# Causal attention in a two-layer transformer kernel: the diagonal mask of both score passes added by half-array matmuls, the row maxima carried by DMA

**Trace summary.** How to read it: one execution, slowest core, us unless ns; L and a number is a source line. 1 busy time by engine, 2 the same in 40 slices (tenths; PEclk the granted TensorE clock), 3 DMA queues, 4 the chain that set the end, 5 groups by cost and what they waited for, 6 DMA issues and landing times. The chain is left out here.

```text
span 4855.2 us, 86408 instructions
## 1 busy us (share of the span) xinstructions
PE 3971.0 (82%) x33337; PEld 1646.2 (34%) x33338; DVE 3275.9 (67%) x6028; ACT 2686.7 (55%) x3336; POOL 593.7 (12%) x534
## 2 busy tenths in 40 slices
PE   6599999999998987885648699999999998733991
PEld 4223233233232345453324132323323332232661
DVE  3588898898888813652114888888889888651224
ACT  2277777777786832101114478777787786611220
POOL 0200000000000002005641100000000000134005
PEclk8799999999999965886768799999999999956995
DMA  2301011011010000105653101101101100041223
GB/s 101 67 1 14 1 15 14 2 14 15 1 14 1 1 1 27 45 18 135 144 125 89 47 2 14 15 2 14 15 1 15 14 2 1 1 152 58 63 65 112
DMA packets 133487, 174.59 MB, mean 36 GB/s; under 512 B 19651, under 2 KB 120181, under 8 KB 129810
## 3 DMA queue, kind: packets, MB, share of 16 engines
q1 hardware_dynamic: 114706, 137.30, 11.1%
q0 software_dynamic: 18432, 32.42, 3.2%
HBM read 106.65 MB, written 66.19 MB: 36 GB/s over the span
## 5 line engine op out<-in xcount | busy, mean ns | idle before, releaser
L729 ACT ACTIVATE prob_a<-ring_a 128x1024 f32<-128x1024 f32 (+3 forms) x2304 | 2159.7, 952 | 606.9 <-PE ring_a L659 331.8
L759 DVE TENSOR_REDUCE block_max_a<-ring_a 128x2 f32<-128x1024 f32 x1792 | 2133.1, 1221 | 254.8 <-PE ring_a L644 233.0
L683 PE MATMUL acc_a<-prob_a,v_head_a 128*32 128x256 f32 x17920 | 1408.1, 381 | 15.4 <-ACT acc_sb_a L741 15.2
L644 PE MATMUL ring_a<-k_stack_a,q_stack_a 50*128 50x512 f16 (+3 forms) x4608 | 873.6, 377 | 265.9 <-ACT prob_a L729 134.1
L659 PE MATMUL ring_a<-q_stack_a,k_stack_a 50*128 50x512 f16 (+3 forms) x4608 | 855.5, 371 | 8.5 <-DVE block_max_a L759 3.1
L764 DVE CUSTOM_DVE_ANT_0 masked_a<-ring_a,mask 128x128 f32<-128x128 f32 (+3 forms) x1024 | 458.6, 487 | 176.6 <-PE ring_a L644 175.6
L683 PEld LDWEIGHTS acc_a<-prob_a,v_head_a 128*32 128x32 f32 x17920 | 374.1, 108 | 568.7 <-issue 515.5
L659 PEld LDWEIGHTS ring_a<-q_stack_a,k_stack_a 50*128 50x128 f16 x4608 | 218.8, 93 | 833.4 <-issue 450.6
L644 PEld LDWEIGHTS ring_a<-k_stack_a,q_stack_a 50*128 50x128 f16 x4608 | 222.7, 93 | 679.5 <-ACT prob_a L729 401.6
L602 POOL MEMSET q_stack_a<- 2x4096 f16 x32 | 112.1, 3504 | 2238.9 <-PE ring_a L663 2237.9
L736 ACT ACTIVATE q_stack_a<-aux_a 2x512 f16<-2x512 f32 x256 | 150.9, 590 | 199.8 <-PE aux_a L695 193.4
(11 more groups left out here) (251 smaller groups left out, 3202.0 us busy)
## 6 DMA issues: line engine op xcount, KB each, us to landing
re_wu<-in_L_up SPq DMA_DIRECT2D x64, 256.0 KB, 2.8
q_stack_a<-q_parts SPq DMA_DIRECT2D x96, 128.0 KB, 6.9
k_stack_a<-k_parts SPq DMA_DIRECT2D x96, 128.0 KB, 7.2
queue<-fn_nil SPq DMA_DIRECT2D x9, 1024.0 KB, 10.8
fe_x_in<-queue SPq DMA_DIRECT2D x72, 128.0 KB, 2.0
results<-fe_y_sb SPq DMA_DIRECT2D x72, 128.0 KB, 1.7
q_parts<-part SPq DMA_DIRECT2D x32, 256.0 KB, 2.1
k_parts<-part SPq DMA_DIRECT2D x32, 256.0 KB, 2.1
```

What stands on the lines that cost most here:

```text
L644: last = nc.tensor.matmul(ring[:, place["T", m], h, 0:width], q_stack[p][rows, j * CH + t * P:j * CH + (t + 1) * P], k_stack[p][rows, u * ...
L683: last = nc.tensor.matmul(acc[rows, tiles[0] * P:2 * P], v_head[:, i % 2, h, u * TPC + t, :], weights, start=first, stop=final, skip_group ...
L729: nc.scalar.activation(prob[:, m % RING, :, c0:CH], ring[:, place["S", m], :, c0:CH], ACT.Exp, scale=1.0 / SCORE).then_inc(exp_done, 1)
L759: nc.vector.tensor_reduce(best, ring[:, place["T", m], :, :], AX.X, ALU.max).then_inc(top_taken, 1)
```

**Old kernel.**

| What | Before |
|---|---|
| median of 3 runs | 4867.06 us (4864.73 to 4871.22) |
| the profiled execution | 4856.96 us, span 4855.2 us |
| TensorE matmul (PE) busy | 3971.0 us, 82% of the span |
| VectorE (DVE) busy | 3275.9 us, 67% |
| ScalarE (ACT) busy | 2686.7 us, 55% |
| 600 to 1000 us (attention of layer 0), busy of 400 us | PE 377.72, DVE 355.10, ACT 312.52, clock 1.00 |

**Reference program.**

```python
# layer 0 (layer 1: the same with other weights, its mask also lower-triangular)
scores = jnp.einsum('bhki,bhqi->bhkq', k, q) / math.sqrt(HS)      # HS = 16
mask = jnp.arange(n)[:, None] <= jnp.arange(n)[None, :]          # n = 4096
scores = jnp.where(mask, scores, jnp.float32(NEG_INF))
prob = jax.nn.softmax(scores, axis=2)
combined = jnp.einsum('bhkq,bhkl->bhql', prob, v)
```

**Modification.** The mask of the maximum pass is added by matmuls of half the array (64 rows, one half for each head, 64 columns each), and VectorE takes one plain maximum over both heads. In pass S the two full-array mask matmuls become four of half the array. The row maxima are turned by a VectorE transpose of 32x32 blocks, stored to DRAM by four DMAs and loaded into the query stack by two; the small matmuls and ScalarE's two copies are gone. The rows of the maximum move behind the others in the stack (rows 48 and 49), so that pass T uses 48 rows and needs no zeros there. `AHEAD` is 10 in place of 6.

```diff
-STACK = [(0, 0, 0), (HS, 1, 0), (2 * HS + PARTS, 0, 1)]
-TOP_ROW = 2 * HS
+STACK = [(0, 0, 0), (HS, 1, 0), (2 * HS, 0, 1)]
+TOP_ROW = 3 * HS
-AHEAD = 6
+AHEAD = 10
+QUAD = 32
...
-                due += [(clock + 1, "B", chunk[t]), (clock + 2, "C", chunk[t]), (clock + 4, "N", chunk[t])]
+                due += [(clock + 1 + n, kind, chunk[t]) for n, kind in enumerate("BCDN")]
...
+                def neg_rows(c):
+
+                    i, j, u, t = units[ends[c]]
+                    sp.wait_ge(neg_turned_ready, c + 1)
+                    past(sp, neg_rows_set[c % 2], c // 2 * NEG_ROWS)
+                    for r in range(2 * PARTS):
+                        sp.dma_start(e.neg_rows[c % 2, r].rearrange("(t a r) -> a t r", t=TPC, a=P // QUAD), neg_turned[r:P:QUAD, c % 2, :, :]).then_inc(neg_stored, 16)
+                    sp.wait_ge(neg_stored, (c + 1) * 2 * PARTS * 16)
+                    for h in range(2):
+                        rows = slice(h * HALF + TOP_ROW, h * HALF + TOP_ROW + PARTS)
+                        sp.dma_start(q_stack[i % 2][rows, j * CH:(j + 1) * CH], e.neg_rows[c % 2, h * PARTS:(h + 1) * PARTS]).then_inc(neg_rows_set[c % 2], 16)
+
...
                     for h in range(2):
-                        rows = slice(h * HALF, h * HALF + SR)
+                        rows = slice(h * HALF, h * HALF + TOP_ROW)
...
+                    if u == j:
+                        for w in range(2):
+                            for h in range(2):
+                                rows, to = slice(h * HALF, (h + 1) * HALF), slice(t * P + w * HALF, t * P + (w + 1) * HALF)
+                                last = nc.tensor.matmul(ring[:, place["T", m], h, to], e.half_later[rows, w, :],
+                                                        e.half_ident[rows, w, w * HALF:(w + 1) * HALF], start=False, stop=w == 1)
                     last.then_inc(top_ready, 1)
...
                     if u == j:
-                        for h in range(2):
-                            last = nc.tensor.matmul(ring[:, place["S", m], h, c0:c0 + P], e.ident_b[:, :], e.later[:, :], start=False, stop=True)
+                        for w in range(2):
+                            for h in range(2):
+                                rows = slice(h * HALF, (h + 1) * HALF)
+                                last = nc.tensor.matmul(ring[:, place["S", m], h, c0:c0 + (w + 1) * HALF], e.half_ident[rows, w, :],
+                                                        e.half_later[rows, w, 0:(w + 1) * HALF], start=False, stop=w == 1)
                     last.then_inc(scores_ready, 1)
...
-                    for t in range(TPC):
-                        for h in range(2):
-                            row = h * HALF + TOP_ROW
-                            last = nc.tensor.matmul(aux[row:row + PARTS, t * P:(t + 1) * P], neg_part[:, t, h, :], e.ident_h[:, :],
-                                                    start=True, stop=True)
-                    last.then_inc(neg_rows_ready, 1)
...
-                        nc.scalar.activation(q_stack[i % 2][rows, j * CH:(j + 1) * CH], aux[rows, :], ACT.Copy).then_inc(neg_rows_set, 1)
...
-                    if u < j:
-                        nc.vector.tensor_reduce(best, ring[:, place["T", m], :, :], AX.X, ALU.max).then_inc(top_taken, 1)
-                    else:
-                        width = P * (t + 1)
-                        past(dve, top_taken, m - 1)
-                        for h in range(2):
-                            last = nc.vector.tensor_tensor_reduce(masked[:, t % 2, h, 0:width], ring[:, place["T", m], h, 0:width], e.mask[:, CH - width:CH],
-                                                                  1.0, 2 * MASKED, ALU.add, ALU.max, best[:, h, :])
-                        last.then_inc(top_taken, 1)
+                    width = P * (t + 1) if u == j else CH
+                    nc.vector.tensor_reduce(best, ring[:, place["T", m], :, 0:width], AX.X, ALU.max).then_inc(top_taken, 1)
...
+                def turn_neg(c):
+                    dve.wait_ge(second_neg, c + 1)
+                    if c >= 2:
+
+                        dve.wait_ge(neg_stored, (c - 1) * 2 * PARTS * 16)
+                    nc.vector.transpose(neg_turned[:, c % 2, :, :], neg_part[:, :, :]).then_inc(neg_turned_ready, 1)
```

More of the change, by code:

```diff
@@ L105, in setup @@
         guard = sb("guard", [P, 2, D])
+        upper = sb("upper", [P, 2, 2, P], BF16)
         rows = ctx.enter_context(nc.psum_tensor("rows", [P, 10, D], F32))
@@ L137, in _ @@
                 nc.gpsimd.memset(e.ident[:, :], 0.0).then_inc(pool_step, 1)
-                nc.gpsimd.memset(e.mask[:, :], 0.0).then_inc(pool_step, 1)
                 nc.gpsimd.memset(e.ones[:, :], 1.0).then_inc(pool_step, 1)
-                nc.gpsimd.memset(e.later[:, :], 0.0).then_inc(pool_step, 1)
-                pool.wait_ge(pool_step, 4)
+                nc.gpsimd.memset(e.half_ident[:, :, :], 0.0).then_inc(pool_step, 1)
+                nc.gpsimd.memset(e.half_later[:, :, :], 0.0).then_inc(pool_step, 1)
@@ L142, in _ @@
+                nc.gpsimd.memset(upper[:, :, :, :], 0.0).then_inc(pool_step, 1)
+                pool.wait_ge(pool_step, 5)
                 nc.gpsimd.affine_select(out=e.ident[:, :], in_=e.ident[:, :], compare_op=ALU.not_equal, fill=1.0,
                                         base=0, pattern=[[-1, P]], channel_multiplier=1).then_inc(const_made, 1)
-                nc.gpsimd.affine_select(out=e.mask[:, CH - P:CH], in_=e.mask[:, CH - P:CH], compare_op=ALU.is_ge, fill=MASKED,
-                                        base=0, pattern=[[-1, P]], channel_multiplier=1).then_inc(const_made, 1)
@@ L148, in _ @@
[L148 to L152, removed]
+                for w in range(2):
+                    for half, ident, later in ((0, e.half_ident[:, w, :], e.half_later[:, w, :]), (1, upper[:, 0, w, :], upper[:, 1, w, :])):
+                        first = (w - half) * HALF
+                        nc.gpsimd.affine_select(out=ident, in_=ident, compare_op=ALU.not_equal, fill=1.0,
+                                                base=first, pattern=[[-1, P]], channel_multiplier=1).then_inc(const_made, 1)
+                        nc.gpsimd.affine_select(out=later, in_=later, compare_op=ALU.is_ge, fill=MASKED,
+                                                base=-first, pattern=[[1, P]], channel_multiplier=-1).then_inc(const_made, 1)
@@ L154, in _ @@
+                pool.wait_ge(const_made, 9)
+                nc.gpsimd.tensor_copy(e.half_ident[HALF:P, :, :], upper[HALF:P, 0, :, :]).then_inc(const_made, 1)
+                nc.gpsimd.tensor_copy(e.half_later[HALF:P, :, :], upper[HALF:P, 1, :, :]).then_inc(const_made, 1)
             @block.scalar
@@ L169, in _ @@
                 dve.wait_ge(silu_done, 1)
-                dve.wait_ge(pool_step, 4)
+                dve.wait_ge(pool_step, 5)
                 for l in range(2):
@@ L539, in attention @@
         acc_sb = sb("acc_sb", [P, CH // 2])
-        masked = sb("masked", [P, 2, 2, CH])
         block_max = sb("block_max", [P, 2, TPC, 2, NC])
         row_max = sb("row_max", [P, TPC, 2])
-        neg_part = sb("neg_part", [P, TPC, 2, PARTS], F16)
+        neg_part = sb("neg_part", [P, TPC, QUAD], F16)
+        tops = sb("tops", [1, CH], F16)
+        neg_turned = sb("neg_turned", [P, 2, TPC, QUAD], F16)
+        neg_of = neg_part[:, :, 0:2 * PARTS].rearrange("p t (h r) -> p t h r", h=2)
         recip = sb("recip", [P, TPC, 2])
@@ L550, in attention @@
         loaded = [sem("loaded0"), sem("loaded1")]
-        ones_set, zeros_set, v_staged, x_loaded = sem("ones_set"), sem("zeros_set"), sem("v_staged"), sem("x_loaded")
+        tops_made, tops_set, ones_set, v_staged, x_loaded = sem("tops_made"), sem("tops_set"), sem("ones_set"), sem("v_staged"), sem("x_loaded")
         scores_ready, exp_done, pv_done, acc_saved = sem("scores_ready"), sem("exp_done"), sem("pv_done"), sem("acc_saved")
         top_ready, top_taken = sem("top_ready"), sem("top_taken")
-        chain, neg_ready, neg_rows_ready, neg_rows_set = sem("chain"), sem("neg_ready"), sem("neg_rows_ready"), sem("neg_rows_set")
+        tops_known, first_neg, second_neg, neg_turned_ready = sem("tops_known"), sem("first_neg"), sem("second_neg"), sem("neg_turned")
+        neg_rows_set, neg_clear = [sem("neg_rows_set0"), sem("neg_rows_set1")], sem("neg_clear")
+        neg_stored = sem("neg_stored")
         out_ready, out_taken, recip_done = sem("out_ready"), sem("out_taken"), sem("recip_done")
         LOADS = 4 * len(STACK) * 16
-        def count_before(n, kind):
-            return sum(1 for x in steps[:n] if x[0] == kind)
+        NEG_ROWS = 2 * 16
         def slot_free(eng, kind, m):
@@ L580, in load @@
                             sp.dma_start(k_stack[p][row:row + HS, :], e.k_heads[b, 2 * i + h]).then_inc(loaded[p], 16)
-                load(0)
+                def neg_rows(c):
[8 more added lines that the diff above has]
```

(85 more changed lines are left out.)

**After the run.** The kernel now needs 4.6% less time.

| | before | after |
|---|---|---|
| median | 4865.9 us (4 runs, 4863.14 to 4871.22) | 4642.23 us (4 runs, 4640.33 to 4642.38) |
| ratio | | 0.9538, 95% interval 0.9522 to 0.9555 |
| span of the profiled execution | 4855.2 us | 4640.7 us |
| VectorE and TensorE busy, 600 to 1000 us | 355.10 and 377.72 us | 371.90 and 393.49 us |

What follows compares the result with a forecast made beforehand. The prediction took VectorE's maximum to set full-unit attention steps, and TensorE the changed diagonal ones. Its terms, 75 + 40 - 25 - 10 = 80 us less, gave 4785 us, between 4680 and 4890.

Steps and rivals of the forecast that it cites:

- its term: End of each chunk: eight small matmuls and two ScalarE copies go; perhaps 0.3 us on the path, 40 us in all.
- the sum: Attention stages: 75 us (diagonal) + 40 (chunk ends) - 25 (transpose) - 10 (lag) = 80 us less.
- The steps of full units: Attention steps with a full unit: set by VectorE's maximum, 1.22 us busy and 0.09 idle; the change hardly moves them.
- The part that the forecast counted on most: Pass T's 512 diagonal units: one plain maximum replaces two masked ones, 0.15 us less each, 75 us in all.
- the new step: Diagonal unit of pass T: TensorE sets it, with four small mask matmuls joining a narrower T; about 1.15 to 1.25 us.
- the longer lag: Start and end of both attention layers: the longer lag was to cost some 10 us.
- strongest way to a slower kernel: Chunk ends: store and load outlast roughly 8 us, TensorE stops about 1 us times 128, about 4920 us; slower 0.18.
- a transpose more: End of each chunk: VectorE gains a transpose of about 0.2 us, costing 25 us in all.

**Why the kernel became 4.6% faster, and why the forecast of 80 us was too small.**

The change took 224 us off (4865.9 to 4642.23 us). The forecast had the direction right, but said 80 us, and the time fell below its range.

**The main cause is that ScalarE no longer copies the rows of the maxima.** At the end of each of 128 chunks two copies of 0.59 us stood in ScalarE's order ahead of an exponential. That exponential frees the PSUM slot into which TensorE writes the next scores for VectorE, so all three engines lost time. With two copies (1.28 us) put back on ScalarE alone, whose output nothing reads, the changed kernel took 110.8 us more, 0.87 us a chunk: half of the 224 us. The forecast had this mechanism in the right place, but mis-sized its term: it said that "perhaps 0.3 us of it lay on the path, 40 us in all", together with the small matmuls. That was a guess. The trace of before had a better number: at that step the mean interval between two maxima was 1.95 us against some 1.3 us for a mean step, which would have made some 80 us (an estimate).

**The second cause was not in the sum: the mask of the score pass.** The forecast let the change act "on the 512 diagonal units of pass T and on the end of each of the 128 chunks", and so put pass S's mask at nothing without a reason. With that mask put on half-array matmuls, in two kernels with the new rows and the maximum's mask still on VectorE, the time fell by 70 us (4697.84 to 4627.83 us). The steps of full units, of which the forecast said that they hardly move, did not move by it: 1.26 us between exponentials in both. But where pass S is on its diagonal, the exponential waits for the mask, and TensorE's own sequence was at issue. A full-array matmul between two half-array ones started 0.10 us later after its predecessor than a half-array one, and held its successor back by 0.13 us more (medians). With four half-array matmuls of 64 and 128 columns in place of two full ones the exponentials came sooner: the mean interval between their ends fell on those units from 1.17 to 1.02 us, and 0.15 us on 512 units are 75 us, which agrees with the 70. The Trainium skill, "TensorEngine Tiling (Array Packing)", Key Properties, says that changing the tiling mode drains TensorE. These gaps agree with it, but no run here changed the mode without changing the matmuls' number and width.

**The part that the forecast counted on most gives nothing.** It put 75 us on the diagonal of the maximum pass: one plain maximum in place of two masked ones. With that mask back on VectorE the kernel was 14.4 us faster than with the change as it stands; 10.6 us of that show in the attention stages of the traces, and the rest cannot be put down to the mask, because the shared expert's matmuls ran at different granted clocks in the two executions (0.94 and 0.90). The step that failed is "I expect 0.15 us less for each diagonal unit". It did not follow from the forecast's own numbers: 0.90 us for the two masked maxima and 0.34 us of idle time are 1.24 us a unit, and the 1.15 to 1.25 us that it gave TensorE for the new step leave 0.09 us at the most. These sizes were right. VectorE spent 0.90 us on two masked maxima and 0.82 us on a plain one, and the new step took 1.20 us. But VectorE waited for TensorE there, and TensorE got four matmuls more: the idle time before a diagonal maximum grew from 0.27 to 0.37 us, and with the mask on VectorE, all else equal, the step took 1.18 us.

**The start had the wrong sign.** The forecast had it that "the longer lag costs some 10 us at the start and end of both layers". The longer lag alone made the kernel 16.7 us faster. And the constant rows, which GpSimd wrote ahead of the stage and which the change in part drops and in part loads by DMA, had kept TensorE's first matmul back, 32 us after the one before it, in both layers; in the kernel after it came after 17 and 18 us. With half of these rows moved out of the way and nothing else, the kernel before was 26.6 us faster. The forecast did not look at what ended the idle time at the start.

**What spoke against it did not come.** The forecast's strongest way to a slower kernel was that the two DMA hops of the rows would stop TensorE at each chunk. It waited for them four times in 128 chunks, 4.1 us in all.

The parts as measured, each by itself and on different neighbours: 110.8 (copies) + 70 (mask of pass S) + 26.6 (start) + 16.7 (lag) - 14.4 (mask of the maximum pass) = 209.7 us of 224. In the attention stages alone, by the traces, the same parts without the start are 113.0 + 73.3 + 20.3 - 10.6 = 196.0 us of 199. The rest, among it eight small matmuls less and a transpose more for each chunk (0.30 us, where the forecast took 0.2 us and 25 us in all), was not tried by itself. Nor is it settled where the longer lag gives its 16.7 us.

**What to carry to other kernels.**

Price short work of one engine by the interval of the step in which it stands, not by a share that is guessed: 128 pairs of 0.6 us copies, put back on an engine that idled 711 us before its exponentials, cost 110.8 us, because they stood ahead of the instruction that frees a slot. Do not count relief on an engine that waits for another which gets the work. And when parts of a change come together, ask of each part alone which engine's wait it ends: here the mask of the maximum pass, moved from VectorE to TensorE, cost some 10 us under cover of the rest.

**What the runs showed of the hardware that was not expected.**

Two full-array matmuls of 128 columns between half-array ones cost more than four half-array ones of 64 and 128 columns: from the start of S to the end of its mask it was 0.53 us (mean of 512) with the first and 0.40 us with the second, in two kernels that differ in this alone. And 128 sets of six small DMAs, of which SyncE's issues took 0.51 us each for a store and 0.24 us for a load (medians), hid behind some six steps of 1.2 us, but for the 4.1 us that TensorE waited for them.
